# Cross-attention on eight cores: a smaller mask load spread by a matmul, selection matrices made on GpSimd, x loaded first and the engines' orders rearranged

### Which function is being tuned?

```python
H = 512
NH = 32
KVH = 8
HD = H // NH
GROUPS = NH // KVH
EPS = 1e-06
...
def _gqa_forward(hidden_state, encoder_hidden_state, encoder_attention_mask, Wq, bq, Wk, bk, Wv, bv, Wo, bo, gamma, beta):
    b, l, _ = hidden_state.shape
    s = encoder_hidden_state.shape[1]
    q = hidden_state @ Wq + bq
    k = encoder_hidden_state @ Wk + bk
    v = encoder_hidden_state @ Wv + bv
    q = q.reshape(b, l, KVH, GROUPS, HD).transpose(0, 2, 3, 1, 4)
    k = k.reshape(b, s, KVH, HD).transpose(0, 2, 1, 3)
    v = v.reshape(b, s, KVH, HD).transpose(0, 2, 1, 3)
    scale = 1.0 / jnp.sqrt(jnp.asarray(HD, q.dtype))
    scores = jnp.einsum('bkgld,bksd->bkgls', q, k) * scale
    scores = scores + encoder_attention_mask[:, :, None, :, :]
    attn = jax.nn.softmax(scores, axis=-1)
    out = jnp.einsum('bkgls,bksd->bkgld', attn, v)
    out = out.transpose(0, 3, 1, 2, 4).reshape(b, l, H)
    out = out @ Wo + bo
    x = out + hidden_state
    mu = jnp.mean(x, axis=-1, keepdims=True)
    var = jnp.var(x, axis=-1, keepdims=True)
    return (x - mu) * jax.lax.rsqrt(var + EPS) * gamma + beta
```

### What does the change do?

The mask is loaded once, on 32 partitions (64 KB), and a matmul with a selection matrix spreads it to 128 partitions, from where ScalarE copies it to SBUF. GpSimd makes this matrix, the one that repeats the keys and the identity, from a tile of ones; the identity is no longer loaded. The order of loads is mask, x in two parts (the second with the first quarter of Wq), context with the weights of the keys, the second quarter of Wq, Wv, the rest of Wq, the residual, the bias of the projection, Wo, and gamma with beta. TensorE runs the first queries ahead of the keys, the second queries around the repeating of the keys, and projects the first tile wholly before the second. GpSimd adds the bias to the residual of both tiles after the second group's maxima, and VectorE sets the constants. The declarations of semaphores are left out below.

```diff
-WARM_UP = 4
-X_WAIT = 3
+X_WAIT = 4
...
-        first_sb = sb("first_sb", [P, NK * (S + P) + E_ALL])
-        second_sb = sb("second_sb", [P, NK * (T + P)])
-        third_sb = sb("third_sb", [P, 2 * T + NK * P])
-        wq_mid_sb = sb("wq_mid_sb", [P, 2, NK, P])
-        wq_last_sb = sb("wq_last_sb", [P, NK, P])
-        ctx_wk_sb = first_sb[:, 0:NK * (S + P)].rearrange("p (k n) -> p k n", k=NK)
-        early_sb = first_sb[:, NK * (S + P):NK * (S + P) + E_ALL]
-        x_raw = second_sb[:, 0:NK * T].rearrange("p (k n) -> p k n", k=NK)
-        wq_first = second_sb[:, NK * T:NK * (T + P)].rearrange("p (k n) -> p k n", k=NK)
-        mask_raw = third_sb[:, 0:2 * T]
-        wv_sb = third_sb[:, 2 * T:2 * T + NK * P].rearrange("p (k n) -> p k n", k=NK)
+        mask_s_sb = sb("mask_s_sb", [HALF, 2 * T])
+        mask_sb = sb("mask_sb", [P, 2 * T])
+        x_top_sb = sb("x_top_sb", [P, NK - 1, T])
+        x_low_wq_sb = sb("x_low_wq_sb", [P, T + NK * P])
+        ctx_wk_raw = sb("ctx_wk_raw", [P, NK * (S + P) + E_ALL])
+        ctx_wk_sb = ctx_wk_raw[:, 0:NK * (S + P)].rearrange("p (k n) -> p k n", k=NK)
+        early_sb = ctx_wk_raw[:, NK * (S + P):NK * (S + P) + E_ALL]
+        wv_sb = sb("wv_sb", [P, NK, P])
+        wq_sb = sb("wq_sb", [P, NC - 1, NK, P])
+        wq_first = x_low_wq_sb[:, T:T + NK * P].rearrange("p (k n) -> p k n", k=NK)
+        ones = sb("ones", [P, D])
+        mask_pick = sb("mask_pick", [HALF, P])
+        ident = sb("ident", [P, P])
         wo_raw = sb("wo_raw", [P, NC, D])
         wo_hi = sb("wo_hi", [P, NC - 1, D], F32R)
         wo_lo = sb("wo_lo", [P, NC - 1, D], F32R)
         res = sb("res", [P, NT, D])
-        vec_sb = sb("vec_sb", [P, 3, D])
+        bo_sb = sb("bo_sb", [P, D])
+        gamma_beta_sb = sb("gamma_beta_sb", [P, 2, D])
         neg_pick = sb("neg_pick", [P, QPC, P], BF16)
...
+        def x_rows(k):
+            return x_low_wq_sb[:, 0:T] if k == NK - 1 else x_top_sb[:, k, :]
+
...
-            sp.dma_start(first_sb[:], first).then_inc(first_in, 16)
-            sp.dma_start(second_sb[:], second).then_inc(second_in, 16)
-            sp.dma_start(third_sb[:], third).then_inc(third_in, 16)
-            sp.dma_start(wq_mid_sb[:], wq_mid).then_inc(wq_mid_in, 16)
-            sp.dma_start(wq_last_sb[:], wq_last).then_inc(wq_last_in, 16)
+            sp.dma_start(mask_s_sb[:], mask_s).then_inc(mask_in, 16)
+            sp.dma_start(x_top_sb[:], x_top).then_inc(x_top_in, 16)
+            sp.dma_start(x_low_wq_sb[:], x_low_wq).then_inc(x_low_in, 16)
+            sp.dma_start(ctx_wk_raw[:], ctx_wk).then_inc(ctx_in, 16)
+            sp.dma_start(wq_sb[:, 0], wq[0]).then_inc(wq_in[0], 16)
+            sp.dma_start(wv_sb[:], wv).then_inc(wv_in, 16)
+            for c in range(2, NC):
+                sp.dma_start(wq_sb[:, c - 1], wq[c - 1]).then_inc(wq_in[c - 1], 16)
+            sp.dma_start(res[:], x_n).then_inc(res_in, 16)
+            sp.dma_start(bo_sb[:], bo.rearrange("(o n) -> o n", o=1).broadcast_to([P, D])).then_inc(bo_in, 16)
             for h in range(2):
                 cs = slice(h * NC // 2, (h + 1) * NC // 2)
                 sp.dma_start(wo_raw[:, cs, :], wo[:, cs, :]).then_inc(wo_in[h], 16)
-            sp.dma_start(vec_sb[:], vec.rearrange("(o v) n -> o v n", o=1).broadcast_to([P, 3, D])).then_inc(vec_in, 16)
-            sp.dma_start(res[:], x_n).then_inc(res_in, 16)
+            sp.dma_start(gamma_beta_sb[:], gamma_beta.rearrange("(o v) n -> o v n", o=1).broadcast_to([P, 2, D])).then_inc(gamma_beta_in, 16)
...
             def keys():
-                pe.wait_ge(first_in, 16)
+                pe.wait_ge(ctx_in, 16)
+                pe.wait_ge(mask_kept, 1)
                 for k in range(NK):
                     for side in SIDES:
                         last = mm(ps_o[side, 0:S], ctx_wk_sb[:, k, S + side.start:S + side.stop], ctx_wk_sb[:, k, 0:S], start=k == 0, stop=k == NK - 1)
...
                         last = mm(key_place(c)[side], pick[:, c, side], kt[:], start=False, stop=True, skip_group_check=True)
                 last.then_inc(rep_done, 1)
+            def spread_mask():
+                pe.wait_ge(mask_in, 16)
+                pe.wait_ge(mask_pick_ready, 1)
+                mm(ps_o[:], mask_pick[:], mask_s_sb[:], start=True, stop=True).then_inc(mask_spread, 1)
+
             def values():
-                pe.wait_ge(third_in, 16)
+                pe.wait_ge(wv_in, 16)
                 pe.wait_ge(kt_added, 1)
                 for k in range(NK):
...
             def turn_values():
+                pe.wait_ge(ident_ready, 1)
                 pe.wait_ge(vt_repeated, 1)
                 for half in range(2):
-                    last = nc.tensor.transpose(ps_o[:, half * P:(half + 1) * P], vt_rep[:, half, :], early_sb[:, E_ID:E_ID + P])
+                    last = nc.tensor.transpose(ps_o[:, half * P:(half + 1) * P], vt_rep[:, half, :], ident[:])
                 last.then_inc(v_done, 1)
             def queries(c, ks=range(NK)):
                 if c == 0:
-                    pe.wait_ge(second_in, 16)
-                elif c < NC - 1:
-                    pe.wait_ge(wq_mid_in, 16)
+                    pe.wait_ge(x_top_in, 16)
+                    pe.wait_ge(x_low_in, 16)
                 else:
-                    pe.wait_ge(wq_last_in, 16)
-                weights = wq_first if c == 0 else wq_last_sb if c == NC - 1 else wq_mid_sb[:, c - 1]
+                    pe.wait_ge(wq_in[c - 1], 16)
+                weights = wq_first if c == 0 else wq_sb[:, c - 1]
                 if c == 2:
                     pe.wait_ge(queries_added, 1)
...
                     pe.wait_ge(v_ready, GRP)
                 for k in ks:
-                    last = mm(query_bank(c)[:, 0:T], weights[:, k, :], x_raw[:, k, :], start=k == 0 and c != 1, stop=k == NK - 1,
+                    last = mm(query_bank(c)[:, 0:T], weights[:, k, :], x_rows(k), start=k == 0 and c != 1, stop=k == NK - 1,
                               skip_group_check=True)
                 if k == NK - 1:
                     last.then_inc(queries_done, 1)
...
                 for t in tiles:
                     pe.wait_ge(o_norm_done, NT * c + (t + 1 if c == NC - 1 else NT))
-                    nc.tensor.transpose(turned_place(c, t), o_norm[:, c, t, :], early_sb[:, E_ID:E_ID + P]).then_inc(o_t_done, 1)
+                    nc.tensor.transpose(turned_place(c, t), o_norm[:, c, t, :], ident[:]).then_inc(o_t_done, 1)
             def project(c, tiles=range(NT)):
...
             for c in range(2):
                 for q in range(QPC):
                     zero_bank(ps_s[:, c, q, :]).then_inc(s_opened, 1)
-            keep_busy(WARM_UP, ps_o[:])
-            keys()
+            spread_mask()
             keep_busy(X_WAIT, ps_w[:])
             queries(0)
+            keys()
+            queries(1, (0, 1))
             repeat_keys()
+            queries(1, (2, 3))
+            scores(0)
             values()
-            scores(0)
-            queries(1)
+            queries(2, (0, 1))
             turn_values()
-            queries(2, (0, 1))
             scores(1)
             shift(0)
             queries(2, (2, 3))
...
             scores(2)
             outputs(0)
             scores(3)
-            outputs(1, (0,))
             shift(2)
-            outputs(1, (1,))
+            outputs(1)
             turn_outputs(0)
             outputs(2)
             shift(3)
             project(0)
             turn_outputs(1)
+            turn_outputs(2)
             for t in range(NT):
                 outputs(3, tiles=(t,))
-            turn_outputs(2)
-            project(1)
+            project(1, (0,))
             turn_outputs(3, (0,))
             project(2, (0,))
+            project(3, (0,))
             turn_outputs(3, (1,))
-            project(3, (0,))
+            project(1, (1,))
             project(2, (1,))
             project(3, (1,))
...
                 for q in range(QPC):
                     if c >= 2:
                         act.wait_ge(exp_done, QPC * (c - 2) + q + 1)
-                    go(ps_s[:, c % 2, q, :], mask_raw, ACT.Copy).then_inc(mask_placed, 1)
+                    go(ps_s[:, c % 2, q, :], mask_sb[:], ACT.Copy).then_inc(mask_placed, 1)
             def wo_high(c):
                 act.wait_ge(wo_in[c * 2 // NC], 16)
                 go(wo_hi[:, c, :], wo_raw[:, c, :], ACT.Copy).then_inc(wo_hi_ready, 1)
-            act.wait_ge(zeroed, 2)
+            act.wait_ge(eps_set, 1)
             go(table[:], eps[:], ACT.Exp)
-            act.wait_ge(first_in, 16)
-            go(pick[:].rearrange("p c (q g d) -> p (c q) g d", g=GRP, d=HD),
-               early_sb[:, E_ID:E_ID + P].rearrange("p (k o d) -> p k o d", k=KVH, o=1).broadcast_to([P, KVH, GRP, HD]),
-               ACT.Copy).then_inc(pick_ready, 1)
-
+            act.wait_ge(mask_spread, 1)
+            go(mask_sb[:], ps_o[:], ACT.Copy).then_inc(mask_kept, 1)
+            act.wait_ge(s_opened, 2 * QPC)
```

(118 more changed lines are left out.)

### What did one profiled run look like?

How to read it: one execution, slowest core, us unless ns; L and a number is a source line. 1 busy time by engine, 2 the same in 40 slices (tenths; PEclk the granted TensorE clock), 3 DMA queues, 4 the chain that set the end, 5 groups by cost and what they waited for, 6 DMA issues and landing times.

```text
span 45.0 us, 781 instructions; the slowest of 8 cores (43.7 to 45.0 us)
## 1 busy us (share of the span) xinstructions
PE 34.6 (77%) x293; PEld 22.6 (50%) x293; DVE 20.8 (46%) x61; ACT 19.3 (43%) x40; POOL 8.3 (19%) x16
## 2 busy tenths in 40 slices
PE   2999990299999999999997799984999999600000
PEld 1334330287486986588466656850698756000000
DVE  0000020000048895399129999996044606999900
ACT  3900550019844029599799508845833220000000
POOL 5000200000000000000056398079500000403000
PEclk9999999855699999999999999999999999999955
DMA  0289599999999899840000000000000000005051
GB/s 0 32 256 309 91 257 321 282 313 308 208 217 251 359 424 299 288 160 18 0 0 0 0 0 0 0 15 0 0 0 7 0 0 0 0 0 222 11 169 64
DMA packets 1731, 5.49 MB, mean 122 GB/s; under 512 B 192, under 2 KB 448, under 8 KB 1728
## 3 DMA queue, kind: packets, MB, share of 16 engines
q1 hardware_dynamic: 1728, 5.45, 40.9%
HBM read 4.92 MB, written 0.52 MB: 121 GB/s over the span
## 4 chain that ended last, share of the span: by engine, by line
PE 44%; DVE 23%; DMA 17%; POOL 3%; issue 3%; ACT 1%; DVEq 1%; SPq 1%
DMA second_sb<-second 17%; PE ps_w L269 12%; PE ps_s L281 7%; DVE half_max L501 6%; PE ps_y L269 4%; PE ps_o L269 4%; DVE stats L574 3%; DVE centred L583 3%; POOL res L621 3%; DVE y L591 3%; PE ps_y L342 3%; PE ps_s L293 2%; PE ps_y L343 2%; PE ps_y L344 2%; PE ps_y L338 2%
## 5 line engine op out<-in xcount | busy, mean ns | idle before, releaser
L610 POOL TENSOR_TENSOR wo_lo<-wo_raw,wo_hi 128x512 fp32r<-128x512 f32 x3 | 3.8, 1280 | 18.8 <-ACT wo_hi L437 18.8
L501 DVE TRANSPOSE_TENSOR_REDUCE half_max<-ps_s 128x16 f32<-128x512 f32 x8 | 5.2, 694 | 3.4 <-PE ps_s L281 3.4
L433 ACT ACTIVATE ps_s<-third_sb 128x512 f32<-128x512 f32 x8 | 4.4, 594 | 3.7 <-DMA third_sb<-third 3.7
L414 ACT ACTIVATE probs<-ps_s 128x512 f32<-128x512 f32 x8 | 4.3, 591 | 2.2 <-PE ps_s L293 2.2
L269 PE MATMUL ps_w<-second_sb 128*128 128x256 f32 x8 | 3.6, 637 | 2.0 <-DMA second_sb<-second 2.0
L281 PE MATMUL ps_s<-queries_t,k_blk 64*128 64x256 f32 x32 | 4.5, 401 | 0.6 <-ACT ps_s L433 0.6
L492 DVE TENSOR_TENSOR k_blk<-ps_y,first_sb 128x256 f32<-128x256 f32 x4 | 1.4, 416 | 6.7 <-PE ps_y L234 6.7
L269 PEld LDWEIGHTS ps_w<-second_sb 128*128 128x128 f32 x8 | 2.5, 330 | 3.1 <-DMA second_sb<-second 2.5
L281 PEld LDWEIGHTS ps_s<-queries_t,k_blk 64*128 64x128 f32 x32 | 2.8, 186 | 1.8 <-issue 1.4
L342 PE MATMUL ps_y<-wo_hi,o_hi 128*128 128x512 f32 x6 | 3.1, 522 | 0.7 <-ACT ps_y L418 0.7
L546 DVE TENSOR_SCALAR kt<-ps_o,first_sb 128x64 f32<-128x64 f32 x1 | 0.3, 285 | 6.1 <-PE ps_o L225 6.1
(11 more groups left out here) (79 smaller groups left out, 58.2 us busy)
## 6 DMA issues: line engine op xcount, KB each, us to landing
wo_raw<-wo SPq DMA_DIRECT2D x2, 512.0 KB, 12.9
second_sb<-second SPq DMA_DIRECT2D x1, 768.0 KB, 7.5
vec_sb<-vec SPq DMA_DIRECT2D x1, 768.0 KB, 15.0
third_sb<-third SPq DMA_DIRECT2D x1, 512.0 KB, 8.3
wq_mid_sb<-wq_mid SPq DMA_DIRECT2D x1, 512.0 KB, 10.0
res<-x_n SPq DMA_DIRECT2D x1, 512.0 KB, 15.6
first_sb<-first SPq DMA_DIRECT2D x1, 456.0 KB, 4.3
wq_last_sb<-wq_last SPq DMA_DIRECT2D x1, 256.0 KB, 10.4
```

Of the source, the lines that this page charges most:

```text
L414: go(probs[:, c, q].rearrange("p h n -> p (h n)"), ps_s[:, c % 2, q, :], ACT.Exp).then_inc(exp_done, 1)
L433: go(ps_s[:, c % 2, q, :], mask_raw, ACT.Copy).then_inc(mask_placed, 1)
L501: v.tensor_reduce(half_max[:, q], ps_s[:, c % 2, q, :].rearrange("p (h n r) -> p h n r", h=2, r=BLK), AX.X, ALU.max, apply_transpose=True) ...
L610: gp.tensor_tensor(wo_lo[:, c, :], wo_raw[:, c, :], wo_hi[:, c, :].bitcast(F32), ALU.subtract).then_inc(wo_lo_ready, 1)
```

### What were the times without the change?

| | |
|---|---|
| median of 3 runs (range) | 46.59 us (46.52 to 47.72) |
| the profiled execution's own time | 46.8 us |
| its span on the slowest core, core 0 | 45.0 us (other cores 43.7 to 44.9) |
| mean granted TensorE clock, core 0 / the other cores | 0.938 / 0.942 to 0.992 |
| busy: PE, VectorE, ScalarE, GpSimd | 34.6, 20.8, 19.3, 8.3 us |
| granted clock on core 0, 8 to 10, 10 to 12, 12 to 14 us | 0.67, 0.50, 0.97 |
| first_sb, 456 KB | issued at 0.74 us, lands 4.3 us after its issue |
| second_sb, 768 KB | issued at 1.17 us, lands 7.5 us after its issue |
| third_sb, 512 KB | issued at 1.65 us, lands 8.3 us after its issue |
| wo_raw, both halves | land 12.9 us after their issue (median) |
| one projection matmul in the chain of waits | 0.23 us |

### What was expected?

TensorE was taken to bound the middle and the waits around it the two ends; 1.4 to 2 (front) + 1.3 (residual) + 0.7 (tile order) is 3.4 to 4 us less, 3.45 taken from 46.59: 43.1 us, range 41.8 to 45.0.

### Did it help?

New time over old: 0.970, so faster.

The kernel after took 45.42 us in the median of 4 runs (44.83 to 46.76), the kernel before 47.16 (46.52 to 47.76) beside it; the ratio is 0.970, with a 95% interval of 0.960 to 0.980. Some executions of most kernels here are some per cent slower than the others of the same kernel, among them the profiled one of the kernel after (46.76 us); the ratios leave these out, the medians do not. The median lies just above the range of the prediction (41.8 to 45.0), and the change gave 1.4 us where 3.45 were forecast (0.030 of 46.6 us).

The account below looks back on a forecast made before the run.

Parts of the forecast that it names:

- I expect the full clock: queries(0) ends near 9: Front, first group's queries on TensorE: x there near 7 us, TensorE busy to about 6, so full clock, ending near 9.
- the forecast 1.4 to 2 us: Front, up to the third group's scores: 2 us less on the slow-clock core, some 1.4 us on cores without the drop.
- strongest way to a slower time: Front: mask or pick late, TensorE idles, queries and keys at half clock add 3 to 4 us; about 47.6 us; slower 0.05.
- The front at full speed: Front on cores without the clock drop: third group's scores start some 1.4 us earlier.
- What held up the first scores: Front: the mask, placed only from 10.00 to 12.15 us, makes the first group's scores start at 13.52.
- The residual and its placement: Back, before the first projection: GpSimd's addition (1.30 us) and the placement (0.61) leave the path, about 1.3 us less.
- The first tile wholly before the second: Back, projections: three matmuls of 0.23 us leave the way to the first stats, 0.7 us less.
- The two terms of the back together: Back, last maxima to first stats: residual off the path, 1.3 us, plus first tile projected wholly first, 0.7 us.
- The tail behind the first stats: End of the kernel, from the first stats (37.48 us) on: stays as it was.

### Why was the prediction only half right?

**Outcome and main cause.** The kernel became 1.4 us faster by the ratio of 0.970, and not 3.45. The gain comes from the back: from the end of the last maxima (VectorE's fourth) to the first stats (the start of the normalisation) every core takes 6.25 to 6.27 us instead of 7.95 to 7.98. Most of the missing part was lost in the first 16 us, where TensorE ran at half speed on most cores. The cause that an experiment isolates is the added mask matmul on 32 of 128 rows: with the same matmul on 128 rows, 96 of them zeros, the kernel took 44.05 us, ratio 0.940 (0.930 to 0.950). That is 1.4 us less by the two ratios (0.030 of 46.6 us), and 1.0 us less than the mean of the kernel after's two fastest executions (44.83 and 45.20). The forecast's last 0.65 us (3.45 against 2.8) are in steps that were over-sized, below.

**The step that failed: "I expect the full clock: queries(0) ends near 9".** These are the first group's queries. On the slowest core they started at 8.10 us and ended at 11.85. The prediction took it that a TensorE kept busy until about 6 us, with x there near 7, would be at full clock. It was busy to 5.9 us on that core. What it had not asked is whether the new filling would bring and hold the speed that the old one had brought. In the trace of the kernel after, only 2 of 8 cores ran the first queries at full speed; on two the granted clock fell to 0.50 after 1.66 and 2.20 us of idling, and on four TensorE had not yet reached its speed when they began. In the kernel before, all eight cores had reached it, and two fell back after 2.02 and 1.63 us of idling. With the back part of before put back, the new front gave a ratio of 1.004 (0.988 to 1.021): the forecast 1.4 to 2 us did not show on the slowest core, which sets the time. The prediction had half clock in front as its strongest way to a slower time, but tied it to a late mask. The mask matmul began at 3.62 us on every core, at once behind the zero matmuls; the mask was not late, its matmul was the trouble.

**The two levels.** The Trainium skill, "TensorE: Matmul & The Clock Gate", section "Wait — 56ns, not 53.3ns?", gives 426.7 ns from one 512-column matmul to the next at 1.2 GHz and 215.7 ns at 2.4 GHz. The trace agrees: the four zero matmuls took 1.89 to 1.91 us before the rise (three gaps of 0.43 us and one matmul of about 0.6) and 1.04 us behind it (three gaps of 0.22 and one of 0.39).

**The front at full speed, still over-sized.** On cores without the drop the front was forecast to gain 1.4 us. Core 2, at full speed in both traces, started its third scores 0.97 us earlier. Its first queries started 0.73 us earlier (7.91 to 7.18). The forecast had taken the slowest core's 8.73 us as the start before and 7 us as the start after; the eight cores lay between 7.63 and 8.73 before and between 6.95 and 8.10 after.

**What held up the first scores, misread.** The prediction put their start at 13.52 us down to the mask, which was placed only by 12.15. Chain of waits, core 0, kernel before:

```profile
8.73 3.64 PE ps_w L269 x8
12.38 0.64 PE ps_y L234 x16
...
13.04 0.43 DVE k_blk L492
...
13.52 1.14 PE ps_s L281 x8
```

On this core the scores came behind the queries at half clock, the repeating of the keys and VectorE's copy of them, and the mask had been in place for 1.4 us. On core 2 the mask did delay them: ScalarE passed the queries on only when it had placed the mask, at about 12.0 us. In the kernel after that core's mask was placed by 8.04 us, and yet its first scores started at 12.55 us against 12.51, as the second queries now ran ahead of them. The 0.97 us came behind that point, where the second queries had stood before.

**The residual and its placement, forecast at 1.3 us.** GpSimd's addition of the bias to the residual and ScalarE's copy of it into PSUM left the chain as said, and the last exponentials start 0.65 us behind the last maxima instead of 1.93. But the step was over-sized: with only the order of tiles put back (on the kernel with the mask matmul on 128 rows), the stretch from the last maxima to the first stats took 7.06 us, so the residual, with the smaller changes of order around it, is worth 0.92 us. The rest of the 1.3 us goes to TensorE's own work. Before, the addition (1.30 us), the placement (0.61) and three projection matmuls (0.97) took 3.02 us with the issues between them, and TensorE did its other three beside; now it has the subtraction of the maxima (0.61) and all six projection matmuls (1.39) to do in 2.04 us.

**The first tile wholly before the second, forecast at 0.7 us.** Right in kind, slightly under-sized: 0.81 us, since one turning of 0.11 us also left the way. The two terms of the back together are 1.73 us against the forecast 2.0.

**The tail behind the first stats** stayed, 7.5 us on the slowest core both before and after (37.48 to 45.0).

**What the parts need from each other.** The late orders alone, on the loads of before, gave a ratio of 0.987 (0.961 to 1.013), which settles nothing; but their trace shows a loss that the full change does not have. There the residual landed last, and on two of eight cores GpSimd's additions ran so late that an operation of VectorE on 16 columns took 1.23 and 1.25 us instead of 0.17. On these cores the new order of loads is part of the gain in the back; what that is worth in time was not measured.

### What carries over to other kernels?

A filler matmul that keeps TensorE occupied does not have to bring its full speed. After changing what runs ahead of the first real matmuls, compare the durations of like matmuls on every core, since the recorded granted clock can read 1.00 all the while. A program on eight cores is as fast as its worst core, so a gain in front is read from the cores that lose their speed and not from the fastest. An operation moved off the path to another engine is worth what the next wait leaves of it (here 0.92 of 1.3 us), and only while it does not run beside an engine that it slows.

### What did the runs show of the hardware that was not expected?

- With no gap over 0.03 us from 0.95 us to past 11 us, TensorE ran at half speed all that time on one core of the kernel after (the first six matmuls of the queries took 2.90 us against 1.53), and its granted clock read 1.00. With the mask matmul on 128 rows this was seen on none of 24 cores in three kernels. Why the rows matter was not shown, and neither was whether the zeros in the added rows play a part.
- The length of the idling did not decide the fall to half clock. With the mask matmul on 32 rows a core fell after 1.17 us (the back part of before put back), with it on 128 rows one survived 1.98 us. The rows are not needed for it either: in the kernel before, with no mask matmul, core 4 fell after 1.63 us and core 1 survived 2.23 us, as their first queries show (core 4, then core 1):

```profile
8.64 3.50 PE L269 MATMUL ps_w<-second_sb 128*128 128x256 f32 x8 [1.63 <-DMA second_sb<-second]
```

```profile
8.39 1.99 PE L269 MATMUL ps_w<-second_sb 128*128 128x256 f32 x8 [2.23 <-DMA second_sb<-second]
```

  Why no core fell in the three kernels with 128 rows, where 22 of 24 idled before x, stays open.
- GpSimd held VectorE up: 1.23 us instead of 0.17 for a two-input operation on 16 columns while GpSimd added to two tiles of 128x512, ending with them (25.06 and 25.03 us). GpSimd itself lost nothing (2.51 us against 2.50 on core 2). The Trainium skill, "GPSIMD Engine Reference", section "Specifications", says that GpSimd's interfaces to SBUF are shared with VectorE, with contention for VectorE's instructions that have two SBUF inputs; the trace agrees.
- The selects on GpSimd were cheap and early: 0.30 us for the mask's matrix, 0.85 us for 128x512 and 0.28 us for 128x128, all done by 2.93 us:

```profile
1.56 0.30 POOL L638 TENSOR_SCALAR_AFFINE_SELECT mask_pick<-ones 32x128 f32<-32x128 f32 x1 [0.67 <-DVE ones L567]
1.83 0.85 POOL L640 TENSOR_SCALAR_AFFINE_SELECT pick<-ones 128x512 f32<-128x512 f32 x1
2.65 0.28 POOL L642 TENSOR_SCALAR_AFFINE_SELECT ident<-ones 128x128 f32<-128x128 f32 x1
```

That is the timeline of GpSimd in the kernel after, core 2; the first of them waited for VectorE's tile of ones.
